# Four narrow edge passes: groups of 16 columns in place of 28, with 10 columns on TensorE and 6 gathered

**Profiler page.** One profiled execution on the slowest core, in us unless ns is written; L12 is line 12 of the kernel. 1 busy time (PEld: TensorE's weight loads), 2 busy tenths in 40 slices (PEclk: granted clock), 3 DMA queues, 4 the chain that ended last, 5 costly groups with the idle time before them and its releaser, 6 DMA issues.

```text
span 8965.9 us, 198172 instructions
## 1 busy us (share of the span) xinstructions
PE 6126.7 (68%) x80111; PEld 5887.4 (66%) x80111; DVE 7159.1 (80%) x13409; ACT 2044.9 (23%) x2824; POOL 7002.6 (78%) x5079
## 2 busy tenths in 40 slices
PE   5888836666666666666666660788858888588884
PEld 5888835555555555555555550788858888488884
DVE  7999959999999999999999995777747767477674
ACT  0000024444444444444444442000000000000000
POOL 5777768888888888888888885677776777677775
PEclk9999967777777777777777775899978999799997
DMA  3333323333333333333333332222212222122221
GB/s 85 87 86 86 85 50 112 114 110 111 112 115 110 111 111 116 110 110 111 116 111 111 111 116 89 46 45 46 47 28 46 47 45 46 24 49 47 44 47 23
DMA packets 794205, 721.33 MB, mean 80 GB/s; under 512 B 216528, under 2 KB 753936, under 8 KB 794096
## 3 DMA queue, kind: packets, MB, share of 16 engines
q1 hardware_dynamic: 619088, 619.16, 21.8%
q0 software_dynamic: 170064, 98.99, 7.9%
q10 hardware_dynamic: 5008, 2.59, 0.1%
HBM read 225.81 MB, written 497.71 MB: 81 GB/s over the span
## 4 chain that ended last, share of the span: by engine, by line
POOL 54%; issue 26%; DVE 12%; PE 3%; DMA 3%; ACT 1%; SPq 0%; POOLq 0%; DVEq 0%; ACTq 0%
POOL hsrc L429 29%; POOL msg L429 21%; PE ps L698 3%; DVE run L1000 3%; POOL got L429 2%; DVE msg L978 1%; DVE wide_buf L963 1%; DVE st L963 1%; DVE dbuf L809 1%; DMA sidx<-src_sorted 1%; DMA msg<-feat,sidx 1%; DVE junk L1009 1%; DVE junk L1007 1%; POOL wide_buf L429 1%; DVE val L809 0%
## 5 line engine op out<-in xcount | busy, mean ns | idle before, releaser
L429 POOL DMA_INDIRECT hsrc<-feat,aidx x1568 | 3598.7, 2295 | 566.3 <-issue 545.3
L429 POOL DMA_INDIRECT msg<-feat,sidx x2352 | 2268.6, 965 | 835.1 <-issue 731.1
L737 PE MATMUL ps<-idm,z 128*102 128x128 f32 x4704 | 1055.8, 347 | 1620.6 <-DVE z L809 1420.4
L698 PE MATMUL ps<-parts,wide_buf 128*128 128x112 bf16 x32928 | 1720.5, 218 | 525.6 <-DVE wide_buf L963 525.5
L698 PEld LDWEIGHTS ps<-parts,wide_buf 128*128 128x128 bf16 x32928 | 1703.3, 101 | 543.4 <-issue 448.5
L753 PE MATMUL ps<-wsb,zT 102*128 102x192 f32 (+1 forms) x9408 | 1976.2, 358 | 0.0
L698 PE MATMUL ps<-parts,st 128*128 128x112 bf16 x32928 | 1742.2, 219 | 301.4 <-DVE st L963 301.4
L698 PEld LDWEIGHTS ps<-parts,st 128*128 128x128 bf16 x32928 | 1724.8, 102 | 317.8 <-DVE st L963 317.7
L753 PEld LDWEIGHTS ps<-wsb,zT 102*128 102x128 f32 x9408 | 1864.8, 230 | 19.4
L737 PEld LDWEIGHTS ps<-idm,z 128*102 128x102 f32 x4704 | 668.7, 162 | 1800.2 <-issue 1461.8
L614 ACT ACTIVATE zT<-ps 102x384 f32<-102x384 f32 x1568 | 770.1, 491 | 1714.2 <-PE ps L737 1714.2
(11 more groups left out here) (212 smaller groups left out, 4255.5 us busy)
## 6 DMA issues: line engine op xcount, KB each, us to landing
state_tab<-st SPq DMA_DIRECT2D x448, 896.0 KB, 5.3
dbuf<-quot_tab SPq DMA_DIRECT2D x224, 448.0 KB
run_tab<-run SPq DMA_DIRECT2D x224, 224.0 KB
msg<-feat,sidx POOLq DMA_INDIRECT x2352
top_tab<-smax SPq DMA_DIRECT2D x224, 128.0 KB
hsrc<-feat,aidx POOLq DMA_INDIRECT x1568, 3.4
efs<-in_ef SPq DMA_DIRECT2D x224, 59.5 KB, 1.9
msg<-in_x,sidx POOLq DMA_INDIRECT x784
```

Of the source, the lines that this page charges most:

```text
L429: return pool.indirect_dma_start(dest, None, table, rows_at(idx))
L698: last = nc.tensor.matmul(ps[:, 4 * s + t // PB, (t % PB) * QW:(t % PB + 1) * QW].rearrange("p (q c) -> p q c", c=D), hot[s][:, m, t * P:( ...
L737: last = nc.tensor.transpose(ps[0:CW, G, c * P:(c + 1) * P], z[:, s, k, FROM[c] * F:FROM[c] * F + CW], idm[:])
```

**Old kernel.**

| what | value |
|---|---|
| median of three executions | 8969.7 us |
| the profiled execution | 8967.75 us, its span 8965.9 us |
| mean granted TensorE clock | 0.834 of full speed |
| TensorE busy | 6126.7 us (68%) |
| VectorE busy | 7159.1 us (80%) |
| GpSimd busy | 7002.6 us (78%) |
| ScalarE busy | 2044.9 us (23%) |

**Task.**

```python
m = jnp.tanh(x[src] * edge_weight[:, None])                  # pass 0
L0 = jax.ops.segment_sum(m, dst, num_segments=N)
# L1: attention over the edges, 256 values an edge (not touched)
msg = inputs[src] * edge_weight1                             # pass 1
L2 = jax.ops.segment_max(msg, dst, num_segments=N) @ W.T + b
agg = jax.ops.segment_sum(x[src], dst, num_segments=N)       # passes 2 and 3
h = jax.nn.relu(((1.0 + eps) * x + agg) @ wa + ba) @ wb + bb
# each layer: x = layernorm(x + layer(x))
```

**Change tried.** A group is 16 columns, of which 6 are gathered and 10 fetched by TensorE; a pass has 98 groups. TensorE takes the ten columns in a loop of five blocks of two, and later gathers of a group wait for its blocks. All source indices are loaded once into `sidx`, and ScalarE copies six columns of them to `cidx` for each group; the weights of a pass are loaded once. The destination slices are fetched in the first 50 groups of pass 0 only, and each is counted once; the second count is taken from the neighbouring node's. The selecting product is one instruction in place of four. Some small buffers move to make room, which the diff leaves out.

```diff
@@ constants
-U = 28
-R = 14
+U = 16
+R = 10
+TB = 2
+RB = R // TB
 A = U - R
 G = 7
+SL = (NB + 1) // 2
+NS = 2 * SL
@@ buffers
-        sidx = sb("sidx", [P, 2, U], I32)
-        wts = sb("wts", [P, 2, U])
+        sidx = sb("sidx", [P, K], I32)
+        cidx = sb("cidx", [P, 2, A], I32)
...
+        wts = z[:].rearrange("p a g c -> p (a g c)")[:, 0:K]
...
+        slot = [ps[:, 4 * s:4 * s + 4, :].rearrange("p b (t c) -> p (b t) c", c=P) for s in range(2)]
@@ SyncE, narrow_pass
-                def load(g, s):
-                    sp.dma_start(sidx[:, s, :], src[:, bass.ds(g * U, U)]).then_inc(q["idx"][s], 16)
-                    if n < 2:
-                        sp.dma_start(wts[:, s, :], (ew, ew1)[n][:, bass.ds(g * U, U)]).then_inc(q["w"][s], 16)
...
+                if n < 2:
+                    sp.dma_start(wts, (ew, ew1)[n]).then_inc(s_wts, 16)
                 if n == 0:
+                    sp.dma_start(sidx[:], src).then_inc(s_sidx, 16)
@@ GpSimd, narrow_pass
                     for s in range(2):
-                        pool.wait_ge(q["idx"][s], 16 * (done + j + 1))
+                        pool.wait_ge(q["idx"][s], done + j + 1)
                         if not first:
                             pool.wait_ge(used[s], done + j)
                         pool.sem_inc(s_pool, 1)
                         for u in range(A):
-                            gather(msg[:, s, u, :], table, sidx[:, s, u:u + 1]).then_inc(q["got"][s], 16)
-                        if n == 0:
+                            blocks = u * RB // A
+                            if blocks:
+                                pool.wait_ge(q["pick"][s], (done + j) * RB + blocks)
+                                pool.sem_inc(s_pool, 1)
+                            gather(msg[:, s, u, :], table, cidx[:, s, u:u + 1]).then_inc(q["got"][s], 16)
+                        if slice_:
                             pool.wait_ge(s_pidx[s], j + 1)
                             pool.sem_inc(s_pool, 1)
                             gather(slices[:, s, :], dst, pring[:, s:s + 1]).then_inc(s_slice[s], 16)
@@ ScalarE
+            def next_indices(g, s):
+                nc.scalar.activation(cidx[:, s, :], sidx[:, bass.ds(g * U, A)], ACT.Copy).then_inc(q["idx"][s], 1)
+
+            def index_round(n, j):
+                for s in range(2):
+                    act.wait_ge(q["got"][s], (n * HALF + j + 1) * (16 * A))
+                    next_indices(2 * j + 2 + s, s)
...
+            def tanh_round(j, more=True):
+                for s in range(2):
+                    if more:
+                        act.wait_ge(q["got"][s], (j + 1) * (16 * A))
+                        next_indices(2 * j + 2 + s, s)
                     act.wait_ge(q["mul"][s], j + 1)
                     nc.scalar.activation(val[:, s], val[:, s], ACT.Tanh).then_inc(q["act"][s], 1)
@@ TensorE, fetch
-                    for t in range(R):
-                        for m in range(Q):
-                            for part in range(3):
-                                last = nc.tensor.matmul(
-                                    ps[:, 4 * s + t // PB, (t % PB) * QW:(t % PB + 1) * QW].rearrange("p (q c) -> p q c", c=D),
-                                    hot[s][:, m, t * P:(t + 1) * P], parts[:, m * Q:(m + 1) * Q, part, :],
-                                    start=m == 0 and part == 0, stop=m == Q - 1 and part == 2)
-                    last.then_inc(q["pick"][s], 1)
+                    pe.sem_inc(s_pe, 1)
+                    with pe.Fori(0, R // TB) as b:
+                        for i in range(TB):
+                            for m in range(Q):
+                                for part in range(3):
+                                    last = nc.tensor.matmul(
+                                        slot[s][:, bass.ds(b * TB + i, 1), 0:QW].rearrange("p a (q c) -> p (a q) c", c=D),
+                                        hot[s][:, m, bass.ds((b * TB + i) * P, P)], parts[:, m * Q:(m + 1) * Q, part, :],
+                                        start=m == 0 and part == 0, stop=m == Q - 1 and part == 2)
+                        last.then_inc(q["pick"][s], 1)
@@ VectorE, one_hots
-                        dve.wait_ge(q["pick"][s], done + j)
+                        dve.wait_ge(q["pick"][s], (done + j) * RB)
@@ VectorE, pick
-                    dve.wait_ge(q["pick"][s], done + j + 1)
-                    for b in range(-(-R // PB)):
-                        steps = min(PB, R - b * PB)
-                        last = tt(picked[:, b * PB:b * PB + steps],
-                                  ps[:, 4 * s + b, 0:steps * QW].rearrange("p (r q c) -> p r q c", q=Q, c=D),
-                                  amask[:, b * PB:b * PB + steps].unsqueeze(3).to_broadcast([P, steps, Q, D]), ALU.mult)
-                    last.then_inc(q["read"][s], 1)
+                    dve.wait_ge(q["pick"][s], (done + j + 1) * RB)
+                    tt(picked, slot[s][:, 0:R, 0:QW].rearrange("p r (q c) -> p r q c", c=D),
+                       amask[:].unsqueeze(3).to_broadcast([P, R, Q, D]), ALU.mult).then_inc(q["read"][s], 1)
@@ VectorE, round_
-                            dve.wait_ge(q["w"][s], 16 * (done + j + 1))
-                            tt(val[:, s], msg[:, s], wts[:, s, :].unsqueeze(2).to_broadcast([P, U, D]),
+                            tt(val[:, s], msg[:, s], wts[:, bass.ds(g * U, U)].unsqueeze(2).to_broadcast([P, U, D]),
                                ALU.mult).then_inc(q["mul"][s], 1)
...
-                        if n == 0:
+                        if slice_:
                             dve.wait_ge(s_slice[s], 16 * (j + 1))
-                            node = nid[:, bass.ds(g, 1)]
-                            hold(v.tensor_scalar(junk[:], slices[:, s, :], node, 0.0, ALU.is_le, ALU.add,
+                            hold(v.tensor_scalar(junk[:], slices[:, s, :], nid[:, bass.ds(g, 1)], 0.0, ALU.is_le, ALU.add,
                                                  accum_out=cle[:, bass.ds(g, 1)]))
-                            hold(v.tensor_scalar(junk[:], slices[:, s, :], node, 0.0, ALU.is_lt, ALU.add,
-                                                 accum_out=clt[:, bass.ds(g, 1)]))
```

More of the change, by code:

```diff
@@ L51 @@
 HG = 4
-assert NB % 2 == 1 and NB // 2 + 1 < NG // 2 and NB % DC == 0 and K % (2 * G) == 0 and NG >= NB and G * D == DW
+assert NB % 2 == 1 and SL < NG // 2 and NB % DC == 0 and K % (2 * G) == 0 and NG % 2 == 0 and G * D == DW and R % TB == 0
 CONT, BOTH, CONT_NEG, BOTH_NEG = range(4)
@@ L104, in gnn_program @@
         neg, keep = resets[:, 0, :], resets[:, 1, :]
[L105 to L109, removed]
+        nidi = sb("nidi", [P, NS + 2], I32)
+        nid = sb("nid", [P, NS + 2])
+        node_id = nid[:, 1:NS]
+        pidx = sb("pidx", [P, NS])
+        cle = sb("cle", [P, NS])
         full = sb("full", [P, NB])
-        endf = sb("endf", [P, NB])
+        endf = sb("endf", [P, NS])
         endi = sb("endi", [P, NB], I32)
@@ L117, in gnn_program @@
         fidx = sb("fidx", [P, 3], I32)
-        diag = sb("diag", [P, 3, P])
         frow = sb("frow", [P, P])
@@ L162, in gnn_program @@
         smax = sb("smax", [P, G - 1, DD])
+        spare = smax[:].rearrange("p g c -> p (g c)")
+        vT = spare[:, 0:NCH * P].rearrange("p (c q) -> p c q", q=P)
+        diag = spare[:, NCH * P:(NCH + 3) * P].rearrange("p (a q) -> p a q", q=P)
+        wts = z[:].rearrange("p a g c -> p (a g c)")[:, 0:K]
         st = sb("st", [P, 2, G, TW])
@@ L180, in gnn_program @@
         quot_src = flat[:, K:2 * K]
-        compared = flat[:, 0:NG * P].rearrange("p (b q) -> p b q", b=NG)
+        compared = flat[:, 0:NS * P].rearrange("p (b q) -> p b q", b=NS)
         SW = DC * 2 * DD
@@ L197, in gnn_program @@
         cT = nu[:].rearrange("p b c -> p (b c)")[:, 0:6 * P].rearrange("p (t q) -> p t q", q=P)
-        vT = sb("vT", [P, NCH, P])
         bd = sb("bd", [P, 5, DW])
@@ L243, in gnn_program @@
         s_sp = sem("s_sp")
+        s_pe = sem("s_pe")
         s_idxr = sem("s_idxr")
@@ L263, in gnn_program @@
         s_out = sem("s_out")
-        NARROW = ("idx", "w", "quot", "hot", "pick", "read", "got", "mul", "act", "run", "put")
+        s_sidx = sem("s_sidx")
+        s_wts = sem("s_wts")
+        NARROW = ("idx", "quot", "hot", "pick", "read", "got", "mul", "act", "run", "put")
         narrow = {k: ring(f"n_{k}") for k in NARROW}
@@ L300, in load_quot, with round_ @@
                                  .partition_broadcast(P)).then_inc(q["quot"][s], 16)
-                def round_(j, more, more_quot):
+                def round_(j, more_first, more_second):
                     for s in range(2):
@@ L307, in round_ @@
                                      run[:, s].rearrange("p u c -> p (u c)")).then_inc(q["put"][s], 16)
-                        if more:
-                            load(2 * j + 2 + s, s)
-                        if more_quot or (more and s == 0):
+                        if (more_first, more_second)[s]:
```

(105 more changed lines are left out.)

**Predicted.** Before, GpSimd was taken to bound the three later passes and VectorE the first. 8,970 us plus 250 for the later passes (11.2 us a group) plus 200 for the first gave 9,420, predicted as 9,400, range 9,170 to 9,800.

**After the run.** Run time went up by 9.2%.

The changed kernel takes 9785.2 us (median of eight executions, 9782.2 to 9786.8) against 8967.0 us: slower by 818 us, a ratio of 1.092 with a 95% interval from 1.0901 to 1.0938.

A forecast was written before the change was run, and what follows sets the result against it.

The forecast's parts named there:

- GpSimd stops being the limit: In the three passes after the first, gathers fall from 784 to 588 a pass, 7.7 us per group of 16.
- 10.4 to 11.6 us, plus five loop turns: TensorE's time for a group's 10 columns (210 matmuls); turns put at 0.5 us, already over 16 columns' old 10.4 us.
- VectorE's terms: VectorE's instructions per 16-column group: comparisons 3.4 us, product 1.3, reduction 2.05, scans 2.5, the rest equal, about 10.7 together.
- Pass 0: First pass, bound by VectorE before: 98 x 11.6 + 50 x 2.2 = 1,247 us against 1,047, 200 more.
- The way to the other side: TensorE at its fastest burst, groups of 9.8 us in every pass, halved counting pays: near 8,850 us; chance of faster 0.06.

**Why the direction held and the size was too small.**

The forecast was 9,400 us, between 9,170 and 9,800. The measured 9,785 us lies 15 us inside the upper end: the direction and the way to it held, and the loss was forecast at little more than half of the 818 us.

**The main cause.** The change put more work on TensorE and cut it into pieces that TensorE pays for one by one, so that TensorE instead of GpSimd sets passes 1, 2 and 3 and the second half of pass 0, at a worse rate a column. A group of 16 columns took 12.23 us, 0.764 us a column, where 28 columns had taken 17.7 to 17.95, about 0.635. Of the 818 us, 383 are TensorE's loop turns: with the loop written out and all else kept the kernel took 9402 us. The other 435 us are the sizes: in the new structure with the old groups of 28 and 14 columns the kernel took 8970.5 us, a ratio of 0.9998 to the kernel before. That kernel had the loop too, with seven turns a group, and they cost nothing there, since GpSimd set the group. So the turns have their price only with the new sizes.

**What the sizes cost, stage by stage.** With the loop written out, pass 0 still lost 213 us, pass 1 101 and passes 2 and 3 about 80 each, less some 39 us gained outside the passes. All four are then set by VectorE: it has 98 rounds for 56, and a round's instructions shrink less than its columns. A scan went from 262 to 243 ns when its columns went from 28 to 16, and the count over a whole slice of the destination list stayed at 1,846 ns. In passes 2 and 3 a group took 10.85 us; in 400 us of them VectorE had no wait that was put down to TensorE, while TensorE waited about 0.4 us a group for the one-hots. TensorE's share would have cost nearly as much by itself: its 210 matmuls were busy for 10.44 of the 10.85 us, and 98 such groups are 1,023 us, more than the 973 us that a pass took before. With 8 columns on TensorE and 8 gathered, which makes both engines' work smaller, these two passes still took 1,036 and 1,039 us, now set by GpSimd.

**"GpSimd stops being the limit": right.** In 400 us of pass 2 of the changed kernel it idled 203, where it had not waited for another engine before, and taking its waits for TensorE's blocks away left the time at 9788.6 us.

**"10.4 to 11.6 us, plus five loop turns": the step that was mis-sized.** The forecast gave the five turns 0.5 us and a group 11.2 us. That price was a guess without a row. The traces show up to 0.30 us a turn (a block of 42 matmuls every 2.39 us against 2.09 at the unbroken pace), doubling the turns added 1.57 us a group, and taking the five out gave 12.23 - 10.85 = 1.38 us. So the turns cost about 1.4 to 1.6 us a group and not 0.5. The group became 12.23 us: 98 x 1.03 us x 3 passes = 303 us that the sum lacked. The forecast also took 18.1 us for a group of before, where passes 1 to 3 took 17.8 on average, which hid 56 x 0.32 x 3 = 54 us of loss (it divided a window of 400 us, whose edges cut groups, by the scans in it; the groups there took 17.9 us from start to start); 17 us come from measuring a pass from its first scan to the first of its last group. With 28 us more in pass 0 and 36 less outside the passes, the forecast's 450 + 303 + 54 + 17 + 28 - 36 = 816 us, beside the measured 818. All of these misses but the last point the same way, so little cancelled.

The Trainium skill, "Advanced Engine Details and Errata", section "Control Flow Timing", states that a compare-and-branch takes about 108 ns. The traces here show up to 0.30 us for a whole turn of this loop, with its computed addresses and its semaphore count in it; they don't show the branch alone.

**VectorE's terms: right in size.** Comparisons of 3.33 us (forecast 3.4), product 1.32 (1.3), reduction 2.08 (2.05), scans 2.58 (2.5). It waits 1.9 us of a group of 12.23, so its own chain is about 10.3 us (forecast 10.7); in the kernel with the loop written out, where it had no wait for TensorE, its group took 10.85. The forecast's working has a slip: it took 5 us of waiting off the old group of 18.1 and wrote 13, and 13 less the 2.8 us by which the instructions shrink is 10.2. The trace has 101.7 us of waiting ahead of 354 scans, 16 a group, which is 4.6 us a group and leaves 13.5, and from that comes the 10.7. That VectorE's chain and TensorE's bare 10.4 us stand close together was forecast, and it decided what writing the loop out could give.

**Pass 0: right in size, its limit before only half seen.** The forecast was 200 us more, the measurement 228. With slices a group took 13.8 us, as in the sum; the groups without slices took 12.2 us and not 11.6, because TensorE's turns set them as well. The forecast called VectorE the limit of this pass before. GpSimd was full there too: from 400 to 800 us of the kernel before its fetches and the idle time ahead of them make 282.7 + 90.5 + 21.7 + 6.4 = 401 us, and next to nothing of that idle time is a wait.

```profile
L429 POOL DMA_INDIRECT msg<-in_x,sidx x297 | 282.7, 952 | 90.5 <-issue 88.4 <-DMA sidx<-src_sorted 2.1
...
L429 POOL DMA_INDIRECT amax<-dst_sorted,pring x21 | 21.7, 1035 | 6.4 <-issue 6.4
```

With groups of 28 in the new structure VectorE had 14.8 us of work a group in this pass and not 17.0, and the group still took 18.86 us beside 18.80. So halving the count could pay only where GpSimd was relieved too.

**The way to the other side.** It needed 9.8 us a group. TensorE's fastest pace in any run is 49.1 ns a matmul, which is 10.3 us for 210, and VectorE's rounds took 10.85, so this way was closed on both engines; no run of groups of 16 had a pass under 10.6 us a group. The same pace with 28 columns in a group and 16 of them on TensorE gave 8666.6 us: TensorE without a gap at full clock, 0.59 us a column. For this pace the Trainium skill, "TensorE: Matmul & The Clock Gate", section "Back-to-back issue gap", gives about 81 ns a matmul with 128 moving columns. The traces here show 49 ns with 112, so the measurement decides.

**What to carry to other kernels.**

Price work per unit that gets done (here a column) on every engine before moving it, with one term for what each instruction costs in proportion and one for what it costs by being there; smaller groups multiply the second. A loop turn on the engine that is about to become the limit is a term of its own, and it must be counted per pass: 0.3 us looks small, and 1,470 of them in three passes are 440 us. Of these, 364 came back when the loop was written out, and then VectorE was the limit. In one pass more than one engine can be full: relieving one of them gives nothing until the other is relieved too. When an engine is relieved, move only as much as brings the two to the same time; 14 to 16 of 28 columns gained 3.4% together with a written-out loop, and 10 of 16 in narrow groups lost 9.2%.

**What was unexpected in the hardware.**

TensorE kept 49.1 ns for each pair of a weight load of 128 columns and a matmul of 112 over whole passes, without a gap between groups, when no loop turn and no late operand broke in (8,140 in 400 us). Its granted clock was 1.00 there, the upper of its two levels (2.4 GHz), and also with the 0.3 us gaps of the turns, while the gaps of 3 to 4 us in the kernel before went with a clock of 0.93 to 0.96. And some gathers took 1.2 to 1.35 us in place of 0.94: with eight gathers in a group of 16 columns nearly two a group, in the kernel before 0.1 to 0.8 a group by pass. In the groups with few gathers that became a cost that can be measured: 10.7 us for eight, not 10.0. In 600 us of each kernel all gathers over 1.15 us, 102 and 14 of them, overlapped VectorE's comparisons; that these are the cause is not shown.
